# A macaron block with top-64 attention: another order in the short rows, gates first, first unit at once, value columns regrouped

## The chip, the cores and the metric

The kernel runs on one core of a Trainium2 chip. The metric is device time in microseconds (us) from start to end of one execution. A core has TensorE (PE, matrix products), VectorE (DVE), ScalarE (ACT), GpSimd (POOL) and SyncE (SP, which issues all the DMAs here). Each runs its own instructions in order; semaphores tie them together.

## The reference, cut to what matters

```python
x = x + 0.5 * ffn(layernorm(x))          # x is 2 x 1024 x 128
x = x + attention(layernorm(x))
x = x + 0.5 * ffn(layernorm(x))

# attention: 16 heads of 64, 4 memory keys and values ahead of the 1024 own ones
q, k = l2norm(x @ Wq), l2norm([mem_k, x @ Wk]);  v = [mem_v, x @ Wv]
dots = einsum('hg,bgij->bhij', W_pre_th, q @ k.T * 10)      # mix over heads
dots = where(causal, -big, dots)
dots = where(dots < top_k(dots, 64)[-1], -big, dots)        # keep 64 per row
attn = einsum('hg,bgij->bhij', W_post_th, softmax(dots))    # mix again
out  = (attn @ v) * head_scale * sigmoid(x @ Wg + bg)
return out @ Wo
# ffn: silu(gate) * up, then down; inputs and weights rounded to FP4 in blocks of 16
```

## The kernel before

`setup_weights` quantises and turns the feed-forward weights once. A hardware loop then runs over the two batch entries, each time `ffn(b, 0)`, `project`, `attention`, `ffn(b, 1)`. Each of these is a block: all engines meet at a barrier at its end.

`project` loads all weights at its start (SP, one semaphore `inputs_in` for ten DMAs) while VectorE normalises x and TensorE turns it. It then works through `tiles` of 128 rows by 1024 columns: nine pairs of a key and a value tile, the first with the memory rows added by products with 4 rows, then eight pairs of a query tile (`q`) and a gate tile (`g`). A key or query tile goes through ScalarE (square), VectorE (sum), ScalarE (root), VectorE (scaling, L492), TensorE (turning, L575) and ScalarE (copy, L522). ScalarE keeps the order square(k+1), copy(k), root(k+1). Gates get their bias on the way out; sigmoids, scaling by the head and stores to `gate_scratch` come last.

`attention` takes the queries in 16 units of 64. The scores of a unit (`scores`, L1226, on TensorE) are copied to `a_stage` by ScalarE (`stage_pair`, L1132), written to DRAM by SP and read back regrouped, so that the 128 partitions hold 8 queries times 16 heads: one step `t`. There are 128 steps. A step's rows reach `reach(t)` = 4 + 8(t+1) columns. For each step the heads are mixed (`mix`), VectorE copies the result out (`copy_mixed`) and, from step 8 on, the 64th largest value of each row is found. From mean and spread (`a_sigma`) POOL makes a first threshold; ScalarE counts what lies above it; two corrections follow (L878 and L888 on POOL, two more counts on ScalarE). What is left is a rank among the 8 nearest values: POOL's `side` and `rank` (L896, L898), VectorE's `keys` (L988), MAX8 (`a_nearest`, L1046) and a choice (`a_key`). POOL checks that each row has found one (`a_hit`, L912), TensorE sums the hits over the partitions (`sum_hits`, L1258), ScalarE copies the sum (`copy_hits`, L1168) and VectorE reads it and branches (`again_if_missed`): all 128 found, or an exact selection again. Then come the mask, the second mixing together with the turning (`turn`, L1273, `a_at_ps`), the copy to `a_attnT` (L1179) and, in the second half of each unit, the products with the values of the unit before (`values`, L1301), gate, output projection (L1315) and the addition to x.

The steps overlap: at loop step `s` VectorE shifts row group s-2, takes statistics of s, makes keys of s-3, branches and masks s-4. The order of the calls on each engine is written by hand. The POOL calls of a step are, in order: `rank_of_kth(s-3)`, `second_threshold(s-1)`, `first_threshold(s)` (makes `a_first` and `a_negstep`), `third_threshold(s-1)`, `negate_maximum(s)` and `check_key(s-3)`. The value products read one head of all 64 queries, which lies in every 16th float of a partition:

```python
steps = attnT[0:m, c, s0:s0 + G, :].rearrange("p q (i h) -> p (q i) h", h=H)
ins = te.matmul(pv_ps[64 * k:64 * k + 64, h // 2, :], v_sb[0:m, c, h * DH:(h + 1) * DH],
                steps[..., h], ...)
```

## Time and profile before

| | |
|---|---|
| median of three runs | 1965.86 us (1964.41 to 1967.84) |
| profiled execution | 1965.05 us, its span 1963.4 us |
| busy over the span | PE 70%, DVE 71%, ACT 62%, POOL 41% |
| mean granted TensorE clock | 0.79 |
| first entry: set-up, feed-forward | 0 to 25 us, 25 to 88 |
| projection | 88 to 216 |
| attention | 216 to 931 |
| second entry: projection, attention | 1061 to 1189, 1189 to some 1900 |

The granted clock is a share of 2.4 GHz; it is either 0.5 or 1.0. In rows of the timeline the start and the duration come first, then the engine and the line of kernel.py; the idle time before an instruction stands in brackets, with what ended it. SPq is a DMA issued by SP. Each fp32 product is recorded as two matmuls.

### The profile page before, as it was taken

How to read it: one execution, taken by the hardware profiler on the slowest of the kernel's cores; microseconds unless marked ns; L12 is line 12 of the kernel's file. 1: busy time of each engine (PE TensorE's matmuls, PEld its weight loads, DVE VectorE, ACT ScalarE, POOL GpSimd, SP SyncE). 2: the span in 40 equal slices, each digit the busy share in tenths (PEclk: the TensorE clock that was granted, in tenths of full speed). 3: DMA queues.
4: the chain of work that ended last, by engine and by line, in shares of the span. 5: the costliest groups of instructions: out<-in, count | busy, mean ns of one | idle time of the engine just before them, and what ended most of it. 6: DMA issues, size and time to landing. Idle time of an engine off the chain costs nothing. (4 is left out here: it accounts for less than half of the span.)

```text
span 1963.4 us, 59506 instructions
## 1 busy us (share of the span) xinstructions
PE 1372.0 (70%) x21817; PEld 913.6 (47%) x21817; DVE 1400.9 (71%) x4593; ACT 1216.0 (62%) x2769; POOL 807.4 (41%) x2223
## 2 busy tenths in 40 slices
PE   2489146677888888877443982567778888888765
PEld 1334134455555555557322441345555555556553
DVE  5736146778889998993856451567788899999847
ACT  1137345677889988873111472456778899898721
POOL 0000046666666665551000000566666766555400
PEclk9779556678889999877666795567779999988877
DMA  1102433455556666610011034334455666664100
GB/s 45 55 0 70 139 64 79 97 116 131 140 146 168 164 166 147 141 40 11 9 35 55 0 98 119 65 87 97 114 136 144 152 159 172 166 151 111 40 18 11
DMA packets 245593, 189.43 MB, mean 96 GB/s; under 512 B 117777, under 2 KB 241361, under 8 KB 245217
## 3 DMA queue, kind: packets, MB, share of 16 engines
q1 hardware_dynamic: 245216, 184.91, 38.4%
q8 instruction: 176, 2.88, 0.7%
q14 instruction: 201, 1.64, 0.3%
HBM read 94.62 MB, written 90.21 MB: 94 GB/s over the span
## 5 line engine op out<-in xcount | busy, mean ns | idle before, releaser
L870 POOL TENSOR_SCALAR a_first<-a_z_tab,a_sigma,a_mv 128x2 f32<-128x2 f32 x240 | 223.1, 929 | 260.9 <-DVE a_sigma L1062 258.1
L1301 PE MATMUL a_pv_ps<-a_attnT,v_sb 128*64 128x64 f32 (+2 forms) x5056 | 311.2, 293 | 0.7 <-ACT a_attnT_last L1179 0.7
L1301 PEld LDWEIGHTS a_pv_ps<-a_attnT,v_sb 128*64 128x64 f32 (+2 forms) x5056 | 285.3, 161 | 13.1 <-issue 4.5
L1273 PE MATMUL a_at_ps<-a_post,a_probs 64*64 64x64 f32 x10176 | 254.6, 252 | 18.0 <-ACT a_attnT L1179 14.4
L1226 PE MATMUL a_qk_ps<-kT,qT 64*64 64x257 f32 (+15 forms) x2176 | 212.4, 469 | 77.0 <-POOL a_probs L858 39.1
L1242 PE MATMUL a_mix_ps<-a_regrouped,mix_pre 64*64 64x4 f32 (+62 forms) x2064 | 209.5, 483 | 55.8 <-DMA a_regrouped<-score_scratch 51.1
L1179 ACT ACTIVATE a_attnT<-a_at_ps 128x1024 f32<-128x1024 f32 (+7 forms) x256 | 176.4, 689 | 82.3 <-PE a_at_ps L1273 81.1
L1273 PEld LDWEIGHTS a_at_ps<-a_post,a_probs 64*64 64x64 f32 x10176 | 212.4, 160 | 25.2 <-ACT a_attnT L1179 13.2
L945 DVE TENSOR_SCALAR_CACHE_REDUCE a_mixed<-a_mix_ps 128x20 f32<-128x20 f32 (+51 forms) x256 | 179.0, 699 | 46.3 <-PE a_mix_ps L1246 45.1
L1132 ACT ACTIVATE a_stage<-a_qk_ps 128x514 f32<-128x514 f32 (+15 forms) x272 | 161.7, 594 | 76.9 <-DMA score_scratch<-a_stage 41.1
L1155 ACT ACTIVATE a_unused<-a_mixed,a_negt 128x76 bf16<-128x76 f32 (+29 forms) x240 | 180.4, 752 | 44.1 <-POOL a_negt L878 42.7
L854 POOL MEMSET a_ones<- 128x1 f32 x2 | 0.2, 98 | 502.0 <-POOLq L389 502.0
L1258 PE MATMUL a_o_ps<-a_ones,a_hit 128*1 128x1 f32 x480 | 45.3, 163 | 230.0 <-POOL a_hit L912 197.2
L1009 DVE SCALAR_TENSOR_TENSOR a_probs<-a_shifted,a_kth,a_probs 128x76 f32<-128x76 f32 (+29 forms) x240 | 188.2, 784 | 5.8 <-issue 5.1
L1258 PEld LDWEIGHTS a_o_ps<-a_ones,a_hit 128*1 128x1 f32 x480 | 21.3, 81 | 362.4 <-POOL a_hit L912 307.1
L1155 ACT ACTIVATE a_unused<-a_mixed,a_first 128x76 bf16<-128x76 f32 (+29 forms) x240 | 178.9, 745 | 16.7 <-POOL a_first L870 15.7
L1163 ACT ACTIVATE a_probs<-a_mixed,a_negmax 128x12 f32<-128x12 f32 (+51 forms) x256 | 183.6, 717 | 0.0
L1046 DVE MAX8 a_nearest<-a_keys 128x8 f32<-128x76 f32 (+29 forms) x240 | 176.7, 736 | 0.2
L878 POOL TENSOR_SCALAR a_negt<-a_signs,a_negstep,a_first 128x1 f32<-128x1 f32 x240 | 117.8, 491 | 121.9 <-ACT a_unused L1155 110.3
L988 DVE TENSOR_SCALAR a_keys<-a_shifted,a_side 128x76 uint32<-128x76 uint32 (+29 forms) x240 | 120.2, 501 | 55.7 <-POOL a_rank L898 54.7
L1146 ACT ACTIVATE a_unused<-a_shifted 128x76 bf16<-128x76 f32 (+29 forms) x240 | 156.8, 653 | 0.0
L981 DVE TENSOR_SCALAR a_shifted<-a_mixed,a_negt 128x76 f32<-128x76 f32 (+29 forms) x240 | 120.8, 503 | 10.5 <-POOL a_negt L888 9.6
(155 smaller groups left out, 2596.5 us busy)
## 6 DMA issues: line engine op xcount, KB each, us to landing
score_scratch<-a_stage SPq DMA_DIRECT2D x64, 128.5 KB, 2.5
q_scratch<-p_q_out SPq DMA_DIRECT2D x32, 256.0 KB, 3.5
gate_scratch<-p_gates SPq DMA_DIRECT2D x16, 512.0 KB, 3.9
a_gate_u<-gate_scratch SPq DMA_DIRECT2D x32, 256.0 KB, 3.8
score_scratch<-a_stage SPq DMA_DIRECT2D x32, 241.0 KB, 3.6
qT<-q_scratch SPq DMA_DIRECT2D x60, 128.0 KB, 2.7
score_scratch<-a_stage SPq DMA_DIRECT2D x32, 225.0 KB, 3.2
score_scratch<-a_stage SPq DMA_DIRECT2D x32, 209.0 KB, 3.2
```

The costliest lines, as they stand in the source:

```text
L870: g.tensor_scalar(first[:, k, :], z_tab[:, t, :], cell(sigma, t), mv[:, k, 0:1], ALU.mult, ALU.subtract).then_inc(threshold[0], 1)
L945: v.tensor_scalar(mixed[:, t % MIXED, a0:a0 + 2 * n1].rearrange("p (c n) -> p c n", c=2), mix_ps[:, :, 0:n1], 1.0, GONE, ALU.mult, ALU.max ...
L1009: v.scalar_tensor_tensor(out=probs[:, t % PROBS, 0:wd], in0=compared, scalar=cell(kth, t), in1=probs[:, t % PROBS, 0:wd], op0=ALU.is_ge, o ...
L1046: nearest_made = steps.mark(v.max(nearest[:, :], near))
L1132: a.activation(out, qk_ps[:, :, 0:n], ACT.Copy).then_inc(qk_staged, 1)
L1155: a.activation(unused[:, 0:wd], mixed[:, t % MIXED, 0:wd], ACT.Sign, bias=negated, accum_out=cell(signs[:, k], t)).then_inc(counted[k], 1)
L1163: a.activation(probs[:, t % PROBS, 0:wd], mixed[:, t % MIXED, 0:wd], ACT.Exp, bias=cell(negmax, t)).then_inc(exp_ready, 1)
L1179: a.activation(kept.rearrange("p c (b r) -> p b c r", b=2), at_ps[0:m, :, 0:64 * n].rearrange("p b (c r) -> p b c r", c=n), ACT.Copy).then ...
L1226: ins = te.matmul(qk_ps[64 * c:64 * c + 64, k, 0:n], qT[64 * k:64 * k + 64, p, :], kT[64 * k:64 * k + 64, p, a0:a0 + n], start=True, stop= ...
L1242: ins = te.matmul(mix_ps[64 * b:64 * b + 64, c, 0:n], mix_pre[half_rows, :], regrouped[half_rows, t % SLOTS, b, n1 * r:n1 * r + n], start= ...
L1273: ins = te.matmul(at_ps[64 * k:64 * k + 64, b, 64 * j:64 * j + 64], probs[half_rows, t % PROBS, a0 + 64 * k:a0 + 64 * k + 64], post[half_r ...
L1301: ins = te.matmul(pv_ps[64 * k:64 * k + 64, h // 2, :], v_sb[0:m, c, h * DH:(h + 1) * DH], steps[..., h], start=(c == 0 and h < 2), stop=( ...
```

## The change

Six edits.

1. The weights of the projection are allocated ahead of the first feed-forward block and fetched by its SP program, behind x and the feed-forward weights. Those of the gates have a semaphore of their own. They are freed after the projection.
2. In `project` the eight gate tiles come first, then the queries, then keys and values. ScalarE applies bias and sigmoid in one pass out of PSUM; the scaling and the stores follow at once.
3. In `attention` the scores of unit 0 are computed in one go into two banks and copied by one instruction, into a part of `a_attnT`; TensorE no longer waits for POOL's fill of `a_probs` before them.
4. POOL's calls in a step have another order; ScalarE copies the hits before the first count, and TensorE sums them before the scores.
5. Where the row group at the branch reaches less than 600 columns, VectorE branches straight behind `keys`; if the branch is taken, it makes the keys again.
6. The columns of `mix_post` are placed so that within a step `a_attnT` holds for each head 4 neighbouring queries; the value products read runs of 4 floats.

```diff
+            def fetch(sp):
+                sp.dma_start(w["vkqg".index("g")][:, :], wg).then_inc(gate_weights_in, 16)
...
+                for kind, src in (("q", wq), ("k", wk), ("v", wv)):
+                    sp.dma_start(w["vkqg".index(kind)][:, :], src).then_inc(inputs_in, 16)
...
-                tiles = ([(kind, c, m) for c, (_, m) in enumerate(chunks(J)) for kind in "kv"]
-                         + [(kind, c, P) for c in range(NT) for kind in "qg"])
+                tiles = ([("g", c, P) for c in range(PAIRS)] + [("q", c, P) for c in range(NT)]
+                         + [(kind, c, m) for c, (_, m) in enumerate(chunks(J)) for kind in "kv"])
...
-                            a.activation(gates[:, c, :], proj[:, n % 3, :], ACT.Identity,
-                                         bias=bias[:, c:c + 1]).then_inc(g_copied, 1)
+                            act.wait_ge(gate_weights_in, 16 * 4)
+                            a.activation(gates[:, c, :], proj[:, n % 3, :], ACT.Sigmoid,
+                                         bias=bias[:, c:c + 1]).then_inc(g_sig, 1)
...
+                SHORT = 600
...
                     for s in range(T + 5):
-                        if FIRST <= s - 3 < T:
-                            rank_of_kth(s - 3)
...
+                        if FIRST <= s - 2 < T:
+                            rank_of_kth(s - 2)
...
+                        if has_old and old >= FIRST and reach(old) < SHORT:
+                            again_if_missed(old, kt)
                         if has_new:
                             steps.after(stats_made)
...
-                        if has_old and old >= FIRST:
-                            again_if_missed(old)
+                        if has_old and old >= FIRST and reach(old) >= SHORT:
+                            again_if_missed(old, T)
...
+                        if FIRST <= s - 4 < T:
+                            copy_hits(s - 4)
                         if FIRST <= s - 1 < T:
                             count(s - 1, 0)
-                        if FIRST <= s - 4 < T:
-                            copy_hits(s - 4)
...
-                                steps = attnT[0:m, c, s0:s0 + G, :].rearrange("p q (i h) -> p (q i) h", h=H)
+                                steps = attnT[0:m, c, s0:s0 + G, :].rearrange("p q (b x) -> p (q b) x", b=2)
...
-                                                steps[..., h], start=(c == 0 and h < 2),
+                                                steps[..., HALF * h:HALF * h + HALF], start=(c == 0 and h < 2),
...
-                    pe.wait_ge(zeroed, 1)
-                    for p in range(PAIRS):
-                        scores(0, p)
+                    def scores_at_once(n):
+                        for p in range(PAIRS):
+                            for c in range(2):
+                                for k in range(2):
+                                    ins = te.matmul(qk_ps[64 * c:64 * c + 64, k, n * p:n * (p + 1)],
+                                                    qT[64 * k:64 * k + 64, p, :],
+                                                    kT[64 * k:64 * k + 64, p, n * c:n * (c + 1)], start=True, stop=True)
+                        ins.then_inc(qk_ready, 1)
+                        made[0] += 1
...
+                        if FIRST <= s - 4 < T:
+                            sum_hits(s - 4)
                         if u < UNITS:
                             scores(u, p, HEAD)
-                        if FIRST <= s - 4 < T:
-                            sum_hits(s - 4)
...
-                        o = H * (i % (G // 2))
-                        sp.dma_start(dst[H * i:H * (i + 1), o:o + H], src).then_inc(mixes_in, 16)
+                        k = i % (G // 2)
+                        at = slice(H * k, H * k + H) if dst is mix_pre else slice(k, H * (G // 2), G // 2)
+                        sp.dma_start(dst[H * i:H * (i + 1), at], src).then_inc(mixes_in, 16)
```

POOL in one steady step of attention, before (`a_first` of step s opens it; `a_side` and `a_rank` belong to row group s-2):

```order
L870 TENSOR_SCALAR a_first<-a_z_tab,a_sigma,a_mv 128x2 [waits a_spread_ready]
L872 TENSOR_SCALAR a_negstep<-a_step_tab,a_sigma 128x2
L888 TENSOR_SCALAR a_negt<-a_signs,a_negstep,a_base 128x1 [waits a_counted1,a_base_ready]
L905 TENSOR_SCALAR a_negmax<-a_rowmax 128x1 [waits a_mix_copied]
L912 TENSOR_SCALAR a_hit<-a_key 128x1 [waits a_kth_ready]
L896 TENSOR_SCALAR a_side<-a_signs 128x1 [waits a_counted2]
L898 TENSOR_SCALAR a_rank<-a_signs 128x1
L878 TENSOR_SCALAR a_negt<-a_signs,a_negstep,a_first 128x1 [waits a_counted0,a_pool_step]
L881 TENSOR_SCALAR a_base<-a_negstep,a_negt 128x1 [waits a_threshold1]
```

The same engine and place, after:

```order
L888 TENSOR_SCALAR a_first<-a_z_tab,a_sigma,a_mv 128x2 [waits a_spread_ready]
L933 TENSOR_SCALAR a_hit<-a_key 128x1 [waits a_kth_ready]
L909 TENSOR_SCALAR a_negt<-a_signs,a_negstep,a_base 128x1 [waits a_counted1,a_base_ready]
L917 TENSOR_SCALAR a_side<-a_signs 128x1 [waits a_counted2]
L919 TENSOR_SCALAR a_rank<-a_signs 128x1
L892 TENSOR_SCALAR a_negstep<-a_step_tab,a_sigma 128x2
L926 TENSOR_SCALAR a_negmax<-a_rowmax 128x1 [waits a_mix_copied]
L899 TENSOR_SCALAR a_negt<-a_signs,a_negstep,a_first 128x1 [waits a_counted0,a_pool_step]
L902 TENSOR_SCALAR a_base<-a_negstep,a_negt 128x1 [waits a_threshold1]
```

`a_hit` now stands straight behind `a_first`, and `a_negstep` and `a_negmax` stand behind `a_rank` instead of before it.

VectorE in the same steps, before, from the shift to the branch (the body of the branch follows it):

```order
L981 TENSOR_SCALAR a_shifted<-a_mixed,a_negt 128x220 [waits a_threshold2,a_probs_ready]
L1035 BN_STATS a_stats<-a_mixed 128x6 [waits a_mix_copied]
L988 TENSOR_SCALAR a_keys<-a_shifted,a_side 128x212 [waits a_rank_ready]
L1043 BN_AGGR a_mv<-a_stats 128x2 [waits a_dve_step]
L1046 MAX a_nearest<-a_keys 128x8 [waits a_dve_step]
L996 TENSOR_LOAD a_hits [waits a_hits_copied]
L996 ISA x2
L997 COMPARE_AND_BRANCH
```

After, the same piece, and then what follows behind the body of the branch:

```order
L1004 TENSOR_SCALAR a_shifted<-a_mixed,a_negt 128x220 [waits a_threshold2,a_probs_ready]
L1061 BN_STATS a_stats<-a_mixed 128x6 [waits a_mix_copied]
L1011 TENSOR_SCALAR a_keys<-a_shifted,a_side 128x212 [waits a_rank_ready]
L1020 TENSOR_LOAD a_hits [waits a_hits_copied]
L1020 ISA x2
L1021 COMPARE_AND_BRANCH
```

```order
L1071 BN_AGGR a_mv<-a_stats 128x2 [waits a_dve_step]
L1074 MAX a_nearest<-a_keys 128x8 [waits a_dve_step]
L1080 TENSOR_SCALAR a_sigma<-a_mv 128x1 [waits a_dve_step]
L1084 SCALAR_TENSOR_TENSOR a_chosen,a_key<-a_rank_iota,a_rank,a_nearest 128x16 [waits a_dve_step]
L1090 TENSOR_SCALAR a_sigma<-a_sigma 128x1 [waits a_dve_step]
```

The load of the hits and the branch stand between `a_keys` and BN_AGGR; MAX comes behind them.

ScalarE in the projection after the change, from its start to the first two query tiles (before, the Sigmoid pass and its table load stood at the end, behind the last copy of `p_q_out`):

```order
L520 ACTIVATE p_std<-p_std 128x8 [waits p_var_ready]
L523 ACTIVATE p_xT<-p_turned 128x512 [waits p_xnT_ready] x2
L544 ACT_TABLE_LOAD [waits p_gate_weights_in]
L544 ACTIVATE p_gates<-p_proj,p_bias 128x1024 [waits p_proj_ready]
L544 ACTIVATE p_gates<-p_proj,p_bias 128x1024 [waits p_gate_weights_in,p_proj_ready] x7
L550 ACTIVATE p_sq<-p_proj 128x1024 [waits p_proj_ready]
L554 ACT_TABLE_LOAD
L554 ACTIVATE p_nrm<-p_ss 128x16 [waits p_ss_ready]
L550 ACTIVATE p_sq<-p_proj 128x1024 [waits p_proj_ready]
L536 ACTIVATE p_q_out<-p_turned 128x1024 [waits p_turned_ready]
```

The gate tiles go straight from `p_proj` to their sigmoid ahead of all squares, with a table load before and one behind.

## Rows read from the trace of the kernel before

**Rows 1.** Busy time by stretch: us, PE, PEld, DVE, ACT, POOL, clock, DMA, GB/s.

```profile
276.00:560.00 284.00, 211.93 (x3762) 144.19 (x3762) 216.35 (x1009) 203.54 (x617) 190.43 (x556) 0.72 0.48 112
560.00:906.00 346.00, 282.93 (x5866) 195.91 (x5858) 309.30 (x912) 295.40 (x561) 198.38 (x496) 0.89 0.53 131
772.00:779.20 7.20, 7.20 (x177) 5.48 (x171) 6.28 (x18) 6.06 (x11) 3.98 (x10) 1.00 0.64 155
```

**Rows 2.** Timeline of one short step: start, duration, engine, line, what, idle before.

```profile
357.36 0.15 DVE L1052 TENSOR_SCALAR a_sigma<-a_mv 128x1 uint32<-128x1 uint32 x1 [0.83 <-DVE a_nearest L1046]
...
357.83 0.63 POOL L870 TENSOR_SCALAR a_first<-a_z_tab,a_sigma,a_mv 128x2 f32<-128x2 f32 x1 [1.16 <-DVE a_sigma L1062]
...
358.45 0.29 POOL L872 TENSOR_SCALAR a_negstep<-a_step_tab,a_sigma 128x2 f32<-128x2 f32 x1
...
359.18 0.45 POOL L905 TENSOR_SCALAR a_negmax<-a_rowmax 128x1 f32<-128x1 f32 x1
...
360.40 0.35 DVE L988 TENSOR_SCALAR a_keys<-a_shifted,a_side 128x244 uint32<-128x244 uint32 x1 [0.53 <-POOL a_rank L898]
...
360.79 0.42 DVE L1046 MAX8 a_nearest<-a_keys 128x8 f32<-128x244 f32 x1
...
361.64 0.15 DVE L1052 TENSOR_SCALAR a_sigma<-a_mv 128x1 uint32<-128x1 uint32 x1 [0.44 <-DVE a_nearest L1046]
```

**Rows 3.** Who waited for whom, 276 to 560 us, VectorE: us, times, longest.

```profile
DVE a_sigma L1052 <- DVE a_nearest L1046: 28.8, 57, 1.0
DVE a_keys L988 <- POOL a_rank L898: 20.7, 44, 0.6
```

**Rows 4.** Timeline, start of the first projection.

```profile
95.10 0.60 ACT L509 ACTIVATE p_xT<-p_turned 128x512 f32<-128x512 f32 x1 [0.26 <-PE p_turned L552]
...
106.63 2.07 PE L591 MATMUL p_proj<-p_wk,p_xT 128*128 128x512 f32 x2 [11.56 <-DMA p_hscale<-in_head_scale_dram]
```

**Rows 5.** Timeline of one query tile of the first projection.

```profile
175.76 1.09 PE L575 MATMUL p_turned<-ident,p_rows_n 128*128 128x128 f32 x8
...
176.79 1.22 DVE L483 TENSOR_REDUCE p_ss<-p_sq 128x16 f32<-128x1024 f32 x1 [1.09 <-ACT p_sq L536]
176.89 1.02 ACT L522 ACTIVATE p_q_out<-p_turned 128x1024 f32<-128x1024 f32 x1
...
178.05 0.22 ACT L540 ACTIVATE p_nrm<-p_ss 128x16 f32<-128x16 f32 x1
...
178.41 1.88 PE L591 MATMUL p_proj<-p_wq,p_xT 128*128 128x512 f32 x4
...
178.79 1.22 DVE L492 SCALAR_TENSOR_TENSOR p_rows_n<-p_proj,p_rnrm 128x1024 f32<-128x1024 f32 x1
```

**Rows 6.** Busy time, first projection, columns as in rows 1.

```profile
106.70:122.60 15.90, 15.90 (x16) 3.92 (x16) 2.87 (x4) 1.24 (x2) 0.00 (x0) 0.50 0.00 0
...
127.00:199.00 72.00, 70.12 (x257) 34.63 (x255) 45.88 (x64) 51.22 (x64) 0.00 (x0) 1.00 0.21 54
```

**Rows 7.** Timeline, end of the first projection and start of attention.

```profile
200.04 1.28 ACT L545 ACT_TABLE_LOAD   x1
...
215.93 0.34 SPq L782 DMA_DIRECT2D a_z_tab<-in_z_table_dram  x1
```

**Rows 8.** Timeline, first and last step of unit 0 before the score write.

```profile
218.57 0.44 PE L1226 MATMUL a_qk_ps<-kT,qT 64*64 64x34 f32 x8 [19.60 <-POOL a_probs L858]
...
225.00 1.27 SPq L835 DMA_DIRECT2D score_scratch<-a_stage  x2
```

**Rows 9.** Value products (L1301) alone, last unit: us, PE, PEld busy, clock, DMA.

```profile
910.20:914.80 4.60, 4.60 (x82) 4.60 (x84) 0.50 0.01 4
915.80:924.80 9.00, 9.00 (x162) 8.90 (x158) 1.00 0.01 2
```

**Rows 10.** Timeline, the last unit of the first entry.

```profile
910.11 14.84 PE L1301 MATMUL a_pv_ps<-a_attnT,v_sb 128*64 128x64 f32 x256 [0.37 <-ACT a_attnT_last L1179]
...
924.88 2.14 PE L1301 MATMUL a_pv_ps<-a_attnT_last,v_sb 4*64 4x64 f32 x32
```

More of the change, by code:

```diff
@@ L541, in _ @@
                     copy_turned(len(normed) - 1)
-                    act.wait_ge(g_copied, PAIRS)
-                    for p in range(PAIRS):
-                        a.activation(gates[:, p, :], gates[:, p, :], ACT.Sigmoid).then_inc(g_sig, 1)
                 @block.tensor
@@ L834, in _ @@
                         rows = s_dram[0, :, :, 0:width[0]].rearrange("q h (c n) -> c q h n", c=2)
[L835 removed]
+                        sp.dma_start(rows[c], stage_first[64 * c:64 * c + 64]).then_inc(first_written, 16)
                     for t in range(SLOTS - 1):
@@ L1000, in again_if_missed @@
                             v.tensor_copy(shifted[:, t % SHIFTED, 0:wd], mixed[:, t % MIXED, 0:wd])
+                            if kt < T:
+                                flip(keys[:, 0:reach(kt)], shifted[:, kt % SHIFTED, 0:reach(kt)], kt)
                             v.drain()
@@ L1121, in stage_pair @@
                     def stage_pair(u, p, part=EVERY):
-                        if part.start is None and u == 1 and p < 2:
-                            act.wait_ge(first_written, 32)
-                        elif part.start is None and u >= 1:
+                        if part.start is None and (u > 1 or p >= 2):
                             act.wait_ge(written[p % 2], 32 * (4 * (u - 1) + rounds[u] * (p // 2)))
@@ L1352, in macaron_kernel @@
                 w_o = sb(kv, "w_o", [P, PAIRS, D])
-                project(b, kT, v_sb, qT, w_o)
+                with ExitStack() as weights:
+                    inputs, fetch = project_inputs(weights, w_o)
+                    ffn(b, 0, fetch)
+                    project(b, kT, v_sb, qT, w_o, inputs)
                 attention(b, kT, v_sb, qT, w_o)
```

114 lines of the change are left out of this document (64 added, 50 removed).

## The prediction

> **What bounds the kernel now.** I read the busy time of each engine in stretches first, then the timeline at the edges of the stages, and last who waited for whom. The 1963.4 us span is two equal halves (one batch entry each) of feed-forward, projection, attention, feed-forward, after a set-up of some 25 us. Two stretches of the first attention are in [rows 1]. In the first, with short rows, no engine is full: VectorE is busy 216.35 of 284 us, so it idles 68 us, and TensorE 212. In the second it is busy 309.30 of 346 us and idles 37: there it is the bound, with TensorE (283) and ScalarE (295) close behind. In the third, one step of the long rows, TensorE is busy for the whole 7.20 us and VectorE only 6.28.
>
> What bounds a short step is a ring [rows 2]. VectorE begins `sigma` (L1052 at 357.36) and ends it with L1062. POOL makes `first` (357.83, 0.63), `negstep` (0.29), a threshold (L888), `negmax` (0.45), the hit, then `side` and `rank`. Only now can VectorE make `keys` (360.40, after 0.53 idle for `rank`), take the eight nearest (360.79), and pass the branch: `sigma` of the next step starts at 361.64, 0.85 after the start of MAX8, though MAX8 takes 0.42. One turn, from 357.36 to 361.64, is 4.28 us. By [rows 3] the wait for `rank` is 20.7 us in 44 places of the short stretch and the gap at the branch 28.8 in 57.
>
> **Projection.** TensorE idles 11.56 us for the weights before its first product [rows 4]; 0.7 of that is the copy of the turned rows (0.60) with its hand-over, needed anyway, so early weights give 10.9. The early fetch itself (2.6 MB on SP's queue) is issued behind x and the two feed-forward weights, and no engine touches it in the 60 us of feed-forward: nothing. Next, the gates. A query tile now goes round rows, turning, copy, root, rows [rows 5]: turning starts at 175.76 (1.09), the copy at 176.89 (1.02), the root at 178.05, the scaling ends at 178.79 + 1.22 = 180.01, and the next turning starts with it. That is a ring of 4.3 us in which TensorE has 0.9 to 1.1 of turning and 1.9 of queries, so a gate tile (another 1.7 to 1.9) rides for nothing. Taken out and put first, the gates shorten no query tile. They cost their own time: 32 matmul records. The row in [rows 6] gives 15.90 us for 16 at granted clock 0.50 (1.2 GHz), 0.99 each; at 1.00 (2.4 GHz) four take at most 1.88 [rows 5]. From a cold start I count 4 to 7 slow ones and the rest at 0.44: 15 to 18 us, and take 17; all slow would be 32.
>
> The end of the old stage goes: from the table load at 200.04 to the first instruction of attention at 215.93 [rows 7] are 15.9 us of sigmoids, scaling and gate stores. The new stage ends in a copy of 4 columns and a barrier, some 2 us. The sigmoids now come straight out of the gate tiles under TensorE's 1.7 us. The two slow tiles with memory rows (16 of their 20 records are the 15.90 us row) now run at full clock. New place by place: gates 95.8 to 112.8; first query tile 1.9 + 1.0 + 1.2 + 0.2 + 0.5 + 1.2 and 0.6 of hand-over, 119.4; 16 more tiles at 4.38, 189.5; 2 for the memory rows; 2 for the end: 193.5 against 215.93. **Projection: -22 each**, between -7 (all gates slow) and -25. One more table load per batch (Sqrt, Sigmoid, Sqrt) lies under the first square's reduction, 1.28 against 1.22.
>
> The Trainium skill, ScalarE: Activation LUTs, What ACT_TABLE_LOAD costs, gives about 2.66 us for a switch with its drain, where the row shows 1.28; by that the extra load would show for 1.4 us, twice, and the estimate would be 3 us more.
>
> **Opening of attention.** Eight pairs of unit 0 are now scored and copied one by one, after POOL's fill: 218.57 to 225.00, and only then does SP write them [rows 8]. At once: 64 records behind each other, 1 to 3 us from 216.0, one copy of 544 columns at 0.6 (1024 take 1.02), two query loads on SP at 0.6 each in front. The write starts at about 219. **-6 each** (-4.5 to -6.5); the rest of the opening is a DMA chain and only shifts.
>
> **Short rows** (reach below 600, 66 of 120 steps with thresholds). In POOL's new order `negstep` and `negmax` (0.29 + 0.45 = 0.74) no longer stand before `rank`. VectorE can use 0.53 of it, its idle time there; the rest is its own work. Bound from above: the 20.7 us wait for `rank`. Against it the branch: it followed MAX8, whose 0.42 ran under the 0.85; now it follows `keys` (0.35), so 0.1 more shows, 60 times, 6 us. The hit is checked earlier, TensorE sums it before the scores, ScalarE copies it before the first count: the count is then late by up to 0.8 us, but its reader (L878) is itself queued behind the moved `negmax`, so nobody waits; queued behind ScalarE's wait are that count and the staging. 20.7 - 6 is 15; I take **-14 each**, since steps in which TensorE is full give less, between +3 (the wait returns elsewhere) and -22.
>
> **The value products.** The order of columns within a step changes from (row, head) to (head, row): each product reads runs of 4 floats instead of one in 16. The windows in [rows 9] show them at two clocks: 82 records in 4.60 us at 0.50, 56 ns each, and 162 in 9.00 at 1.00, again 56. Every other product here halves (0.99 to 0.44), these do not. Something other than the array's clock holds them. I take 30 ns at full clock (0.44 x 56 is 25, no gain 56). The writes (`a_attnT`) keep their shape, so nothing is paid elsewhere. The last unit: 14.84 + 2.14 us for 288 records [rows 10], alone on the path, the first 5 us at the lower clock: 90 x 56 + 198 x 30 = 11: **-5.5 each** (0 to -8). In **long rows** TensorE-full steps like 772 to 779.2, with 64 such records, free 1.7 us each where VectorE idles 0.9; the late hits go too. Of 37 idle us I take **-10 each** (0 to -20), VectorE being the floor.
>
> The Trainium skill, SBUF — State Buffer, note under Door 1: The DMA port swizzle, says that SBUF is read in lines of 16 bytes and each access that crosses to a new line pays. By that rule runs of 4 floats are free and the 30 ns stand; without it the pace might stay, which is a rival below.
>
> Set-up: `mix_post` is now scattered in single floats, 8 small DMAs beside 12 us of VectorE work: 0 to +3 once.
>
> **Sum.** 22 + 6 + 14 + 10 + 5.5 = 57.5, twice: 115. The profiled execution took 1965.05 (the median is 0.8 above): 1850.
>
> **Rivals.** (a) The rows give nothing: the ring only moves its wait from `rank` to the hit or the branch. For it: the gap at the branch is the larger of the two waits and stays. Against: VectorE idles 0.53 for `rank` itself. Without 14 and 10: 1898. (b) The clock falls in the query part, where TensorE now has 2.8 us of work in 4.3 instead of 97% [rows 6]. A tile would cost 4 x 0.99 and turning at twice 0.95, 5.9 instead of 4.3, 8 times: +13 each, 1876. (c) The value products are held by their weight loads: without 5.5 and half of the 10, 1871. (d) Slower: TensorE and ScalarE now stand at the head of a step until the hit is there. When value products (2 us) are still running, the sum comes late, so do the scores, the first count, both later thresholds, and the ring grows by what the products last over. It must add 115 / 240 = 0.48 us to every step of both entries before the kernel is slower; with +0.7 it is 2018. Against it: a hit is ready some 1 us after `sigma`, and half of the steps have no value products.
>
> **Chances.** Forecast 0.73, (a) 0.11, (b) 0.08, (c) 0.05, (d) 0.03. The stage edges (33.5 each) are almost certain and alone give 1898. With the bounds of the terms, 8 in 10 lie between 1815 and 1900. A measurement can tell 0.2% from no change; faster by more 0.96, within 0.01, slower 0.03.
>
> **What would show it.** Right: first gate product within 1 us of the copy of the turned rows; TensorE at clock 1.00 through the projection, in about 98 us instead of 128; score write 3 us into attention; `keys` no longer waiting for `rank` and a step near 3.9 us at 240 columns; value records at 30 ns at full clock; last unit 11 us. Wrong: ScalarE or TensorE waiting for the hit with VectorE idle as long as before, gates at 0.99, or value records still at 56.

## The result, and the profile after

The changed kernel takes 1810.7 us (median of four runs, 1802.61 to 1825.9), beside 1965.1 for the kernel before: ratio 0.922, 95% interval 0.915 to 0.929. The forecast of 1850 had the direction, but the time lies below its low end of 1815: the gain is 154 us, not 115. The profiled execution took 1805.08 us, 160 less than the one before.

I compare five stages, each measured in the trace of the one profiled execution, between the starts of two instructions: projection (first statistics of `p_stats` to the issue of `a_z_tab`), opening (to the first score write), short rows (VectorE's mask of step 0 to that of step 72), long rows (to the mask of step 127) and last unit (to the first `f_stats`). The stretch between the score write and the mask of step 0, some 25 us, is nearly the same before and after.

| us, entry 1 / entry 2 | before | after | difference | forecast |
|---|---|---|---|---|
| projection | 128.1 / 127.6 | 103.3 / 106.2 | -24.8 / -21.4 | -22 |
| opening | 9.1 / 9.0 | 3.8 / 3.2 | -5.3 / -5.8 | -6 |
| short rows | 322.4 / 321.5 | 288.4 / 287.8 | **-34.0 / -33.7** | -14 |
| long rows | 332.3 / 328.6 | 322.4 / 320.0 | -9.9 / -8.6 | -10 |
| last unit | 26.9 / 26.0 | 17.1 / 17.1 | -9.8 / -8.9 | -5.5 |

Three of the five came as priced. The short rows gave more than twice their term: 39.7 of the 45 us by which the gain of the profiled execution exceeds 115 are theirs. Set-up, which edit 6 might have made up to 3 us longer, shows no more than the 0.5 us by which the first projection starts later (88.4 for 87.9).

How far a single stage can be trusted, two comparisons of equal code show. The version with late weights below has the changed kernel's attention, and its short rows are 285.6 / 286.9, its long rows 322.1 / 323.2: up to 3 us apart. The projection of this code takes 102.5 to 107.7 us over all the versions below. The kernel before took 1960.3 to 1965.3 us beside the four groups of experiments, so medians from different groups carry some 5 us.

The edges first. Timeline of the changed kernel: start of the projection, a query tile, start of attention.

```profile
95.64 0.60 ACT L523 ACTIVATE p_xT<-p_turned 128x512 f32<-128x512 f32 x1 [0.26 <-PE p_turned L562]
96.26 1.28 ACT L544 ACT_TABLE_LOAD   x1
96.34 4.60 PE L597 MATMUL p_proj<-p_xT,p_wg 128*128 128x512 f32 x5 [0.73 <-issue]
...
118.64 1.09 PE L585 MATMUL p_turned<-ident,p_rows_n 128*128 128x128 f32 x8 [2.68 <-DVE p_rows_n L510]
...
122.71 1.09 PE L585 MATMUL p_turned<-ident,p_rows_n 128*128 128x128 f32 x8 [1.26 <-DVE p_rows_n L510]
...
191.68 0.35 SPq L800 DMA_DIRECT2D a_z_tab<-in_z_table_dram  x1
...
191.72 1.14 PE L1353 MATMUL a_qk_ps<-kT,qT 64*64 64x34 f32 x64 [0.54 <-PEq L417]
...
192.92 0.63 ACT L1210 ACTIVATE a_attnT<-a_qk_ps 128x544 f32<-128x544 f32 x1 [1.50 <-PE a_qk_ps L1353]
...
195.43 1.25 SPq L853 DMA_DIRECT2D score_scratch<-a_attnT  x2
```

TensorE idles 0.73 us for its first product where it idled 11.56 [rows 4]. A query tile turns in 4.07 us (118.64 to 122.71). The score write leaves 3.75 us into attention; it was 9.1 [rows 7, 8].

Busy time of the changed kernel by stretch, columns as in rows 1: gates, then queries, keys and values; the steps of attention that [rows 1] shows for before.

```profile
96.00:113.00 17.00, 16.66 (x34) 7.40 (x35) 5.27 (x7) 9.76 (x10) 0.00 (x0) 0.86 0.44 182
113.00:197.00 84.00, 67.48 (x311) 32.87 (x309) 48.86 (x69) 48.12 (x63) 2.58 (x18) 0.98 0.28 77
```

```profile
246.20:499.40 253.20, 185.84 (x3766) 136.40 (x3770) 212.60 (x1013) 201.77 (x622) 184.87 (x559) 0.76 0.53 126
...
704.20:710.60 6.40, 5.48 (x162) 3.79 (x165) 6.00 (x18) 6.27 (x13) 4.18 (x10) 1.00 0.69 163
```

The clock is 0.98 over the queries, keys and values of the first entry. In the second it falls to 0.50 twice for 3.4 us among the keys, and the stage is 2.9 us longer. In the short rows the same steps take 253.2 us instead of 284, with nearly the same work on VectorE (212.60 against 216.35): it idles 41 us instead of 68. In a long step with the same 64 value records, also at full clock, TensorE has 5.48 us of work in 6.40, where it was full for 7.20 (one row group further than in [rows 1]). TensorE is not free everywhere: from 697.6 to 704.2 us, at a clock of 0.74, it is busy for all of the 6.60.

One short step of the changed kernel, the one that [rows 2] shows of before:

```profile
316.30 0.14 DVE L1080 TENSOR_SCALAR a_sigma<-a_mv 128x1 uint32<-128x1 uint32 x1
...
316.83 0.63 POOL L888 TENSOR_SCALAR a_first<-a_z_tab,a_sigma,a_mv 128x2 f32<-128x2 f32 x1 [0.39 <-DVE a_sigma L1090]
...
317.42 0.23 POOL L933 TENSOR_SCALAR a_hit<-a_key 128x1 f32<-128x1 f32 x1
...
318.33 0.19 POOL L919 TENSOR_SCALAR a_rank<-a_signs 128x1 f32<-128x1 f32 x1
318.34 0.42 DVE L1061 BATCH_NORM_STATS2 a_stats<-a_mixed 128x6 f32<-128x256 f32 x1
...
318.62 0.29 POOL L892 TENSOR_SCALAR a_negstep<-a_step_tab,a_sigma 128x2 f32<-128x2 f32 x1
318.68 0.38 DVE L1011 TENSOR_SCALAR a_keys<-a_shifted,a_side 128x244 uint32<-128x244 uint32 x1
...
318.89 0.31 POOL L926 TENSOR_SCALAR a_negmax<-a_rowmax 128x1 f32<-128x1 f32 x1
...
319.40 0.18 DVE L1071 BATCH_NORM_AGGREGATE a_mv<-a_stats 128x2 f32<-128x6 f32 x1 [0.34 <-DVE a_keys L1011]
319.50 0.38 DVE L1074 MAX8 a_nearest<-a_keys 128x8 f32<-128x244 f32 x1
...
319.84 0.15 DVE L1080 TENSOR_SCALAR a_sigma<-a_mv 128x1 uint32<-128x1 uint32 x1
```

The turn is 3.54 us (316.30 to 319.84) where it was 4.28. `rank` ends at 318.52, ahead of the end of BN_STATS at 318.76, so `keys` has no wait: it starts 0.08 before its predecessor has ended. In this step the only gap left is that of the branch. Waits of VectorE, and then of TensorE, in the changed kernel, 246.2 to 499.4 us:

```profile
DVE a_mv L1071 <- DVE a_keys L1011: 25.8, 47, 1.0
DVE x_sb L1130 <- PE a_o_ps L1345: 6.5, 6, 2.0
...
DVE a_keys L1011 <- POOL a_rank L919: 1.9, 2, 1.2
```

```profile
PE a_o_ps L1288 <- issue: 45.5, 29, 2.5
PE a_o_ps L1288 <- POOL a_hit L933: 13.6, 15, 1.9
```

The wait for `rank`, 20.7 us in 44 places in [rows 3], is 1.9 in 2; the gap at the branch stays about what it was. TensorE stands ahead of the sum of the hits for 59 us by its two rows (issue: the profile shows no other releaser).

### The profile page after: what moved, and what is told of

Same layout as the page of the kernel before. It is cut to its first block and busy times, and to the rows that moved or that the text cites. A ratio compares the mean times of both kernels' runs of the same rounds, so it can differ in the third digit from the quotient of the medians.

```text
span 1803.4 us, 59500 instructions
## 1 busy us (share of the span) xinstructions
PE 1220.5 (68%) x21817; PEld 828.9 (46%) x21817; DVE 1390.1 (77%) x4593; ACT 1189.5 (66%) x2741; POOL 813.3 (45%) x2223
## 5 line engine op out<-in xcount | busy, mean ns | idle before, releaser
L888 POOL TENSOR_SCALAR a_first<-a_z_tab,a_sigma,a_mv 128x2 f32<-128x2 f32 x240 | 215.5, 898 | 137.5 <-DVE a_sigma L1090 137.1
L1303 PE MATMUL a_at_ps<-a_post,a_probs 64*64 64x64 f32 x10176 | 258.4, 255 | 26.5 <-ACT a_attnT L1203 25.0
L1272 PE MATMUL a_mix_ps<-a_regrouped,mix_pre 64*64 64x4 f32 (+62 forms) x2064 | 202.7, 468 | 79.5 <-DMA a_regrouped<-score_scratch 64.2
L1256 PE MATMUL a_qk_ps<-kT,qT 64*64 64x257 f32 (+14 forms) x2048 | 208.0, 484 | 35.4 <-ACT a_stage L1156 26.5
L1303 PEld LDWEIGHTS a_at_ps<-a_post,a_probs 64*64 64x64 f32 x10176 | 216.1, 162 | 33.6 <-ACT a_attnT L1203 23.7
L1156 ACT ACTIVATE a_stage<-a_qk_ps 128x514 f32<-128x514 f32 (+14 forms) x256 | 156.4, 611 | 65.2 <-DMA score_scratch<-a_stage 36.4
L1331 PE MATMUL a_pv_ps<-a_attnT,v_sb 128*64 128x64 f32 (+2 forms) x5056 | 196.1, 241 | 0.8 <-ACT a_attnT_last L1203 0.7
L1331 PEld LDWEIGHTS a_pv_ps<-a_attnT,v_sb 128*64 128x64 f32 (+2 forms) x5056 | 180.1, 154 | 13.3 <-issue 4.1
L1272 PEld LDWEIGHTS a_mix_ps<-a_regrouped,mix_pre 64*64 64x64 f32 x2064 | 87.0, 165 | 153.2 <-DMA a_regrouped<-score_scratch 87.6
L899 POOL TENSOR_SCALAR a_negt<-a_signs,a_negstep,a_first 128x1 f32<-128x1 f32 x240 | 96.1, 400 | 95.0 <-ACT a_unused L1179 93.2
```

Of the source, the lines that this page charges most:

```text
L888: g.tensor_scalar(first[:, k, :], z_tab[:, t, :], cell(sigma, t), mv[:, k, 0:1], ALU.mult, ALU.subtract).then_inc(threshold[0], 1)
L1156: a.activation(stage[:, p % 2, 2 * n * r:2 * n * (r + 1)].rearrange("p (k n) -> p k n", k=2), qk_ps[:, :, 0:n], ACT.Copy).then_inc(qk_stag ...
L1256: ins = te.matmul(qk_ps[64 * c:64 * c + 64, k, 0:n], qT[64 * k:64 * k + 64, p, :], kT[64 * k:64 * k + 64, p, a0:a0 + n], start=True, stop= ...
L1272: ins = te.matmul(mix_ps[64 * b:64 * b + 64, c, 0:n], mix_pre[half_rows, :], regrouped[half_rows, t % SLOTS, b, n1 * r:n1 * r + n], start= ...
L1303: ins = te.matmul(at_ps[64 * k:64 * k + 64, b, 64 * j:64 * j + 64], probs[half_rows, t % PROBS, a0 + 64 * k:a0 + 64 * k + 64], post[half_r ...
```

## The experiments

The stage lengths are measured as above; "short" and "long" are given for both entries. None of the edits changes what is computed, except where the text says so.

**Order or values?** Edit 6 alone undone:

```diff
...
-                                                steps[..., HALF * h:HALF * h + HALF], ...
+                                                steps[..., h], ...
...
-                        at = slice(H * k, H * k + H) if dst is mix_pre else slice(k, H * (G // 2), G // 2)
+                        at = slice(H * k, H * k + H)
```

> The changed kernel with edit 6 alone undone: the value products read every 16th float again. In question: the first entry's short rows went from 322.4 to 288.4 us, 34 where I had forecast 14. Theory O (order: the 34 come from POOL's order, the early hits and the early branch): short rows 290 to 295 us, long rows 327 to 332 instead of 322.4, last unit 26.5 instead of 17.1; 2 x (4 + 7 + 9.5) = 41 over the changed kernel's 1811, so about 1852. Theory V (values: TensorE is what the short steps with value products wait for, and the contiguous reads freed it): short rows 304 to 310, long rows 330 or more; 2 x (19 + 9 + 9.5) = 75, so about 1886.

Measured 1852.3 us (1850.4 to 1858.9), short 291.3 / 291.6, long 332.3 / 331.3, last unit 27.7 / 27.7: theory O. Its counterpart, the kernel before with edit 6 alone:

> The kernel before with edit 6 alone. Theory O: short rows 318 to 321 us instead of 322.4, long rows 326 (from 332.3), last unit 17 (from 26.9): 1965 - 2 x (3 + 6 + 9.5) = 1928. Theory V: short rows 302 to 306: 1965 - 2 x (18 + 7 + 9.5) = 1896. The value products alone should run at about 30 ns a record at full clock in the last unit.

Measured 1933.9 (1925.9 to 1938.9), short 321.7 / 323.6, long 321.6 / 321.5, last unit 20.3 / 20.3. By these two pairs the values give the short rows -2 to 4 us, the long ones 7 to 11, and the last unit 5.7 to 6.6 in the old kernel and 10.6 in the changed one, where they also ran at full clock from the start. Timelines of the last unit: contiguous in the changed kernel, and then strided.

```profile
836.92 7.68 PE L1331 MATMUL a_pv_ps<-a_attnT,v_sb 128*64 128x64 f32 x256 [0.37 <-ACT a_attnT_last L1203]
...
844.54 1.15 PE L1331 MATMUL a_pv_ps<-a_attnT_last,v_sb 4*64 4x64 f32 x32
```

```profile
848.40 14.97 PE L1331 MATMUL a_pv_ps<-a_attnT,v_sb 128*64 128x64 f32 x256 [0.36 <-ACT a_attnT_last L1203]
...
863.31 2.01 PE L1331 MATMUL a_pv_ps<-a_attnT_last,v_sb 4*64 4x64 f32 x32
```

Now edits 4 and 5 undone, edit 6 kept:

> The changed kernel with edits 4 and 5 undone (POOL's order, hits after the count and after the scores, branch behind MAX8 everywhere); edit 6 stays. Theory O: short rows 312 to 319 us instead of 288.4 (25 to 30 of the 34 are lost), long rows 324, so about 1811 + 2 x 29 = 1869. Theory V: short rows 300 to 305, the 14 of my forecast lost and the rest kept, so about 1811 + 2 x 16 = 1843.

Measured 1873.5 (1868.6 to 1877.1), short 322.9 / 323.1, long 318.5 / 319.8. All 34 us of the short rows are in edits 4 and 5.

**Which part of the order?** POOL's order alone put back:

```diff
+rank_of_kth(s-3)
 second_threshold(s-1)
 first_threshold(s)
-check_key(s-3)
+scale_steps(s)
 third_threshold(s-1)
-rank_of_kth(s-2)
-scale_steps(s)
 negate_maximum(s)
+check_key(s-3)
```

> The changed kernel with POOL's calls alone in the old order; early hits, early branch and edit 6 stay. If POOL's order carries the short rows (the way my forecast had it): short rows 303 us or more, and the wait of keys for rank back at some 20 us between 236 and 520 us; 1811 + 2 x 15 = 1841. If the branch and the hits carry them: short rows 292 or less, about 1818. If the old order collides with the early branch (the hit is made last, just when VectorE now wants its sum first): short rows 320 or more, 1875.

Measured 1912.1 (1909.1 to 1915.4), short 331.8 / 333.7, long 329.3 / 325.2: the collision, which is worse than undoing both edits. It shows at the branch: between 236 and 520 us VectorE idles 35.4 us there, against 28.6 in the old order (edits 4 and 5 undone), and about as long as there for `rank` (22.0 and 21.2).

The branch, the hits and both:

```diff
-                SHORT = 600
+                SHORT = 0
```

> The changed kernel with edit 5 undone: the branch stands behind MAX8 in all steps; POOL's order, early hits and edit 6 stay. My forecast's account charged the early branch 0.1 us a step, 6 in all: then the short rows shrink from 288.4 to 282 us here, 1811 - 2 x 6 = 1799. The count over VectorE's 60 short steps says otherwise (non-overlapped work fell by 4.4 us and the gap at the branch by 1.6 with the early branch): then 292 to 295, about 1811 + 2 x 6 = 1823.

```diff
-                SHORT = 600
+                SHORT = 2000
```

> The changed kernel with the early branch in all steps, so in long rows too. If what the early branch saves is a fixed piece per step (the first half of the square root hidden behind the next instruction's start), long rows go from 322.4 to 316 to 320 us and the kernel to some 1803. If in long rows the hits come too late for the early place (the sum on TensorE stands behind value products, TensorE being full), VectorE waits and long rows take 330 to 345: 1830 to 1855.

```diff
-                        if FIRST <= s - 4 < T:
-                            copy_hits(s - 4)
                         if FIRST <= s - 1 < T:
                             count(s - 1, 0)
+                        if FIRST <= s - 4 < T:
+                            copy_hits(s - 4)
...
-                        if FIRST <= s - 4 < T:
-                            sum_hits(s - 4)
                         if u < UNITS:
                             scores(u, p, HEAD)
+                        if FIRST <= s - 4 < T:
+                            sum_hits(s - 4)
```

> The changed kernel with the hits' sum behind the scores again and their copy behind the first count; POOL's order and the early branch stay. If the early hits are only there to feed the early branch: hits land at 2.8 us after the add instead of 1.9, keys ends at 2.7, so VectorE waits about 0.4 to 0.6 us more in each short step: short rows 310 to 322, about 1811 + 2 x 28 = 1867. If the hits were never near the branch (POOL makes them early now): short rows 288 to 292, about 1814.

Both of the last two edits (hits late, SHORT = 0), so that only POOL's new order is left:

> The changed kernel with POOL's new order alone: hits late, branch behind MAX8, edit 6 kept. If POOL's order alone carries the short rows (keys no longer waits for rank, 0.46 us a step, and hits at 2.8 are still before the end of MAX8 at 3.1): short rows 290 to 297 us, about 1811 + 2 x 5 = 1821. If it needs the early hits and branch beside it (the wait only moves from rank to the hits, my rival a): 305 to 322, 1845 to 1875.

| | us (range) | short | long |
|---|---|---|---|
| changed kernel | 1810.7 (1802.6 to 1825.9) | 288.4 / 287.8 | 322.4 / 320.0 |
| branch late | 1810.6 (1808.2 to 1815.6) | 292.1 / 293.2 | 320.7 / 317.2 |
| branch early everywhere | 1818.4 (1812.5 to 1822.6) | 290.1 / 290.6 | 317.9 / 320.5 |
| hits late, branch early | 1810.5 (1809.3 to 1811.1) | 295.4 / 293.6 | 315.6 / 317.5 |
| POOL's order alone | 1804.1 (1797.5 to 1807.3) | 288.8 / 287.7 | 315.4 / 316.2 |

POOL's order alone gives the whole 34. By the stages, with early hits the early branch is worth 4 to 5 us of short rows, though the whole kernel shows nothing of it (1810.6 and 1810.7); with late hits it costs 6 to 7. My expectation of 310 to 322 for hits late was far too dear. The early hits cost the long rows 1 to 7. Beside POOL's order the other edits to the rows add up to no gain. That version, 1804.1, has the ratio 0.9185 (0.9157 to 0.9213): its interval lies within that of the changed kernel, so neither is shown to be the faster, and this one has less in it.

**Which of POOL's moves?** From POOL's order alone, hit last or `rank` last:

```diff
 first_threshold(s)
-check_key(s-3)
 third_threshold(s-1)
 rank_of_kth(s-2)
 scale_steps(s)
 negate_maximum(s)
+check_key(s-3)
```

> Starting from the version with POOL's new order alone (hits late, branch behind MAX8; short rows 288.8 us, 1804): POOL's hit goes back to the end of the step, behind negmax; rank stays ahead of negstep and negmax. Theory R (only the wait of keys for rank counted; by my forecast that is all the order gives): short rows stay at 289 to 293, 1804 to 1812. Theory H (the early hit is worth something of its own, since TensorE stands at sum_hits for it, 42.7 us between 236 and 520 us, with scores and value products queued behind): short rows 300 to 310, 1827 to 1847. By a count of places: the wait for rank is 20 of the 34, the rest is the wait of the addition to x for TensorE (7), of the shift (2) and overlap (4).

```diff
 check_key(s-3)
+scale_steps(s)
 third_threshold(s-1)
-rank_of_kth(s-2)
-scale_steps(s)
 negate_maximum(s)
+rank_of_kth(s-2)
```

> The same start; here the hit stays straight behind the first threshold, while rank goes back behind negstep and negmax. Theory R: short rows 309 us or more (20 of the 34 lost), 1845 or more. Theory H: the hit alone keeps half of the gain or more: short rows 298 to 305, 1824 to 1838.

Measured: hit last 1994.2 us (1992.6 to 2001.0), short 335.6 / 338.0, long 363.1 / 369.9, slower than the kernel before; its ratio is 1.018 (1.016 to 1.021). `rank` last 1869.3 (1866.5 to 1873.7), short 323.0 / 321.4, which is the old order's time. Both theories fall: neither move has a share of its own; each alone gives nothing or less, and both together 34 us. With the hit last, `side` and `rank` also pass it, so it comes later than in the old order, where it stood ahead of them. Waits of VectorE in the version with the hit last, in its whole run, and a step of it:

```profile
DVE a_sigma L1080 <- issue: 78.7, 53, 2.0
DVE a_sigma L1080 <- ACT a_hits L1192: 68.2, 53, 1.7
DVE a_sigma L1080 <- DVE a_nearest L1074: 66.0, 106, 1.0
```

```profile
332.45 0.42 DVE L1074 MAX8 a_nearest<-a_keys 128x8 f32<-128x244 f32 x1
332.54 0.23 POOL L933 TENSOR_SCALAR a_hit<-a_key 128x1 f32<-128x1 f32 x1
...
332.82 0.19 PE L1288 MATMUL a_o_ps<-a_ones,a_hit 128*1 128x1 f32 x2 [3.05 <-POOL a_hit L933]
...
333.05 0.16 ACT L1192 ACTIVATE a_hits<-a_o_ps 1x1 int32<-1x1 f32 x1 [1.36 <-PE a_o_ps L1288]
...
334.09 0.15 DVE L1080 TENSOR_SCALAR a_sigma<-a_mv 128x1 uint32<-128x1 uint32 x1 [1.22 <-ACT a_hits L1192]
```

In the short rows `keys` hardly waits for `rank` any more (1.3 us between 245.9 and 543.9), and here VectorE then idles 1.22 us for the hits. Next, VectorE in the old order, 250.4 to 534.8 us, and with `rank` last, 248 to 534 us:

```profile
DVE a_sigma L1079 <- DVE a_nearest L1073: 27.9, 56, 1.0
DVE a_keys L1010 <- POOL a_rank L919: 20.9, 44, 0.7
DVE x_sb L1129 <- PE a_o_ps L1344: 9.3, 6, 2.0
DVE a_shifted L1003 <- POOL a_negt L909: 4.2, 19, 0.3
```

```profile
DVE a_sigma L1080 <- DVE a_nearest L1074: 32.0, 56, 1.0
DVE a_keys L1011 <- POOL a_rank L919: 13.8, 39, 0.5
DVE a_shifted L1004 <- POOL a_negt L909: 10.3, 34, 0.5
DVE x_sb L1130 <- PE a_o_ps L1345: 3.6, 6, 1.0
```

The wait for `rank` shrinks from 20.9 to 13.8, and that of the addition to x for TensorE from 9.3 to 3.6. Against them, the wait of the shift for the third threshold grows from 4.2 to 10.3, since the early hit and `negstep` now both stand before that threshold, and the gap at the branch grows by 5 (27.9 to 32.0, and 1.1 to 2.1 more for which no releaser shows).

**How late may the hit be?** The hit behind the third threshold, behind `rank`, behind `negstep`:

```diff
-check_key(s-3)
 third_threshold(s-1)
+check_key(s-3)
```

> Starting from POOL's new order alone (1804 us, short rows 288.8, the hits copied 2.10 us after the add and the end of MAX8 at 3.1): POOL's hit stands one call later, behind the third threshold, 0.34 us. Deadline theory (a ring over hit, sum, copy and branch that closes only when the hits land behind MAX8): the copy lands at 2.4, still in time, and the third threshold and the shift come 0.2 earlier: short rows 283 to 289, 1790 to 1804. Place theory (every call in front of the hit costs its time, since TensorE stands for it with the scores behind it): plus 0.2 to 0.3 us a step, short rows 301 to 306, about 1835.

```diff
-check_key(s-3)
 third_threshold(s-1)
 rank_of_kth(s-2)
+check_key(s-3)
```

> The hit stands behind rank, three calls later than in the changed kernel (threshold 0.34, side and rank 0.4), so it starts after ScalarE's third count is read. Deadline theory: the copy lands at about 2.8, near the end of MAX8: short rows 288 to 296, 1803 to 1820. Place theory: plus 0.7 a step: short rows 325 or more, long rows longer too, 1880 or more.

```diff
-check_key(s-3)
 third_threshold(s-1)
 rank_of_kth(s-2)
 scale_steps(s)
+check_key(s-3)
```

> The hit stands behind negstep, one call ahead of negmax. With the hit behind negmax as well the step took 4.80 us against 4.02 and the kernel 1994. Deadline theory: the copy lands at about 3.1, at or just behind the end of MAX8: short rows 296 to 312, 1820 to 1870. Place theory: nearly the price of the last place, short rows 328 to 334, 1930 to 1980.

Means over steps 12 to 71 of the first entry, in us after the end of the second `sigma` instruction:

| hit stands | hits copied | MAX8 ends | next `sigma` starts | step | kernel |
|---|---|---|---|---|---|
| old order (edits 4 and 5 undone) | 2.75 | 3.71 | 4.19 | 4.57 | 1873.5 |
| behind `first` | 2.10 | 3.15 | 3.64 | 4.02 | 1804.1 |
| behind the third threshold | 2.23 | 3.18 | 3.69 | 4.08 | 1805.9 |
| behind `rank` | 2.78 | 3.23 | 3.94 | 4.31 | 1846.6 |
| behind `negstep` | 3.11 | 3.27 | 4.18 | 4.56 | 1907.0 |
| last | 3.39 | 3.29 | 4.42 | 4.80 | 1994.2 |

There is a deadline. On average `sigma` starts 0.5 after MAX8, or 1.0 to 1.2 after the copy of the hits, whichever is later. So with `rank` early, hits copied by about 2.6 (3.64 less 1.0 to 1.1, an estimate) cost nothing, and later ones cost nearly in full (3.11 to 3.39, 0.28 more: 0.24 a step). The old order had its hits at 2.75 and paid nothing for it, since its MAX8 ended only at 3.71. The place theory falls: one call later costs 0.06. The deadline theory has the shape, but came out dearer than I had it, 1847 and 1907 for at most 1820 and 1870: I had set the deadline by the end of MAX8, and the load and the branch need the hits half a us ahead of it.

The long rows follow the same path and hold more than half of what the last move costs (22 and 32 of the 87 us between `negstep` and last). Over steps 76 to 123 of the first entry the hits are copied 3.63, 4.43 and 5.13 us after `sigma` with the hit behind `first`, behind `negstep` and last, and the next `sigma` starts at 5.22, 5.69 and 6.17.

A rival is the clock, whose mean is lower in the slower versions (0.81 in the profile with POOL's order alone, 0.78 in those of the old order and of the hit last). It does not carry the difference. Taking only steps 12 to 71 of both entries that ran wholly at one clock in both profiles, the old order takes 0.53 us a step more than POOL's new one at full clock (16 steps) and 0.48 at half (34 steps); the hit last takes 0.58 (19) and 0.70 (36) more. The hit behind `rank` costs 0.03 at full clock (24 steps) and 0.29 at half (32): at which side of the deadline it lands goes with the clock.

**What is the branch worth?** From POOL's order alone (SHORT = 0), no load and no branch in short rows; the exact selection is left out there.

```diff
-                        if has_old and old >= FIRST and reach(old) >= SHORT:
+                        if has_old and old >= FIRST and reach(old) >= 600:
```

> The same start; in steps that reach below 600 columns VectorE neither loads the hits nor branches, so the exact selection is left out there. It prices the branch. If the short step is now VectorE's own chain (work plus the 0.48 us gap at the branch, 29.5 us in 60 steps), the gap goes and half of the root overlaps what is before it (5 us): short rows 255 to 262, 1804 - 2 x 30 = 1744. If another engine's ring is just behind (POOL's thresholds and ScalarE's counts take 3.9 us of a 4.0 us step), short rows 280 to 287, 1790 to 1800.

Measured 1771.8 (1766.6 to 1772.5), short 274.3 / 276.2. Of 29.5 us of gaps 12 to 15 are gained: waits of VectorE for `rank`, for the third threshold and for TensorE's output products come in their place. From this I infer that the rings through POOL and TensorE lie some 0.2 us a step behind VectorE's own.

**What do early weights give?** The fetch issued at the start of the projection, gates' weights still first:

```diff
-                    ffn(b, 0, fetch)
+                    ffn(b, 0)
...
                 def _(sp):
+                    fetch(sp)
                     for p in range(PAIRS):
```

> The changed kernel with the weights of the projection fetched at its start again, the gates' weights first. If early weights give the 10.9 us of my forecast: projection 114 us each instead of 103 to 106, 1811 + 2 x 10.9 = 1833. If putting the gates first already hides most of it (their weights are 0.5 of 2.6 MB and have a semaphore of their own): projection 107 to 110, about 1817.

Measured 1821.8 (1818.8 to 1834.1); projection 116.3 in the first entry and 110.5 in the second, against 103.3 and 106.2. The loss is 13 and 4, on average 8.6. First products of the two entries:

```profile
103.88 2.93 PE L598 MATMUL p_proj<-p_xT,p_wg 128*128 128x512 f32 x3 [9.00 <-DMA p_hscale<-in_head_scale_dram]
...
1004.26 11.98 PE L598 MATMUL p_proj<-p_xT,p_wg 128*128 128x512 f32 x24 [8.77 <-DMA p_hscale<-in_head_scale_dram]
```

TensorE idles 9.00 and 8.77 us where the changed kernel has 0.73 in both entries, so the early fetch gives 8.3 and 8.0 us. What TensorE waits for there is not the gates' weights but the head scales on the same semaphore: in the first entry the weights, issued at 87.60, land after 3.7 us, and the two small DMAs of `p_hscale` behind them after 11.9. The 8.3 and 8.0 are less than the 10.9 of the forecast, which had no gates in front. That the losses are 13 and 4 goes with the clock: with late weights it falls to 0.50 three times for 3.4 us in the first entry, once among the queries and twice among the keys, and never again in the second; in the changed kernel it is the second entry that has two such stretches. What else the projection gains, by the gates in front and by the shorter end, was not tested by itself.

## Why the prediction was right, and where it was wrong

**Projection, -22: right in sum, with terms that were off and cancel.** The first product starts 0.1 us behind the copy of the turned rows (95.64 + 0.60, then 96.34). The gates take 16.2 us (96.34 to 112.52; forecast 17), with the low clock for the first five records. The table load lies under the reduction. Two terms were wrong. "The gates shorten no query tile": they did. A query tile takes 4.07, where the tiles of the old stage took 4.45 on average and the sum had 4.38. And the first key tile with its memory rows costs more than the 2 us it had: from scaling to scaling the two turns beside it are 5.41 and 6.96 us, 3.5 more than two ordinary ones.

The Trainium skill's 2.66 us for a table switch with its drain (ScalarE: Activation LUTs, What ACT_TABLE_LOAD costs) does not show here: the load is a row of 1.28 us, as before, the square in front of it ends 0.02 us ahead, and the root starts 0.02 us behind its end (115.32 + 1.28, then 116.62). The measured times decide.

**Opening, -6: right** (-5.3 / -5.8).

**Short rows, -14: this is the step that failed,** a term that was mis-sized: it measured -34. Its working was "bound from above: the 20.7 us wait for `rank`", less 6 for the branch. The bound was the mistake. Going from the old order (edits 4 and 5 undone) to POOL's new one, VectorE's 60 steps from 12 to 71 shrink from 274.2 to 241.3 us. By its gaps and work:

| VectorE, us in 60 steps | old order | POOL's new order | gained |
|---|---|---|---|
| gap before `keys` (for `rank`) | 21.1 | 1.1 | 20.0 |
| gap before the addition to x (for TensorE) | 9.4 | 2.3 | 7.1 |
| gap before the shift (third threshold) | 4.4 | 2.4 | 2.0 |
| time of `keys` not under its predecessor | 22.3 | 18.2 | 4.1 |
| gap at the branch | 28.5 | 29.5 | -1.0 |
| the rest | | | 0.7 |

The term itself was there (20.0 of 20.7), but it was no upper bound: other waits shrank with it. The early hit, which I had filed under its cost alone, also lets TensorE go on sooner. Waits of TensorE for it in the old order (250.4 to 534.8 us), and in POOL's new order (248.0 to 499.1):

```profile
PE a_o_ps L1287 <- POOL a_hit L933: 82.7, 48, 3.0
```

```profile
PE a_o_ps L1288 <- POOL a_hit L933: 39.8, 42, 2.0
```

TensorE's other waits grow meanwhile, from 1.4 to 20.4 us, as it now waits for data instead. With the early hit the output products come sooner: moved alone, with `rank` last, it takes the wait of the addition from 9.3 to 3.6 us, and with `rank` early but the hit last that wait is 13.4. So most of the 7.1 belongs to the early hit; its path through TensorE was not isolated. And an instruction that no longer waits starts 0.07 us before its predecessor's end (4.1 in 60). That the two moves need each other the table of the hit's places shows: with `rank` early MAX8 ends 0.4 to 0.6 us sooner, and the hits of the old place are then too late for it.

The 6 us charged to the branch had the wrong sign as the kernel stands: by the stages the early branch gains 4 to 5 with early hits, where the first half of the root starts under MAX8 (319.84, with MAX8 ending at 319.88) and no longer behind a gap. With late hits it costs 6 to 7.

**Value products: right,** with 28 ns a record at full clock where I took 30, and at half clock 50 where I had left 56. Windows of the value products alone in the last unit, in the version with POOL's order alone: us, busy time of PE and PEld, clock, DMA share, GB/s.

```profile
831.00:834.00 3.00, 3.00 (x60) 3.00 (x60) 0.50 0.00 0
836.00:840.00 4.00, 4.00 (x144) 4.00 (x142) 1.00 0.01 4
```

The runs of 4 floats doubled the pace at full clock and moved it by a tenth at half clock (56 to 50 [rows 9]). By the rule of 16-byte lines in the Trainium skill (SBUF — State Buffer, note under Door 1: The DMA port swizzle) reads that stay in a line are free; the 56 and 28 ns at full clock agree.

**Last unit, -5.5: mechanism right, size off in the profiled run.** There it is 17.1 us, beyond the bound of -8, because the 288 records ran at full clock from the start (8.8 us). With the low clock at the start, as forecast, they take 11.0 (edit 6 alone; POOL's order alone), the 11 of the forecast, and the stage 19.5 to 20.3. What decides the clock there was not found, so the size beyond the forecast is chance.

**Long rows, -10: right as a sum, for a reason that is half right.** Edit 6 gives 7 to 11 and POOL's order 3 to 4 more. "The late hits go too" was wrong: the early hits cost 1 to 7 there (4 on average over both entries, with either branch). That goes with ScalarE's first count, which ends 0.7 us a step later in the changed kernel than with POOL's order alone (4.16 against 3.46 after the second `sigma`, steps 76 to 123 of the first entry).

**Rivals.** (a), the ring only moves its wait, did not happen in the changed kernel, but is what happens with one of POOL's two moves alone. (b): not among the queries of the changed kernel; the short falls among the keys cost the second entry 2.9 us, not 13. (c): records at 28 ns, no. (d): it exists, but small. With the late branch the early hits cost 3 to 5 us in short rows and 1 to 5 in long ones, some 0.06 us a step (0.03 by the medians, 1810.6 and 1804.1), far from the 0.48 that it needed.

## What to carry to other kernels

In a ring over several engines, one wait's idle time is not an upper bound of what a new order gives: list every instruction that the reordered queue releases, with those waiting for each, and price the sum of moves, since one of two moves can be worth nothing or less without the other. For every flag that a branch reads, work out a deadline (in the short rows here MAX8's end less 0.5 us) and keep its producers ahead of it, at the lower clock too. Reads of an operand in short contiguous runs instead of single strided elements are worth a try wherever a product's pace does not follow the clock.

## What was not expected of the hardware

- Moving one POOL instruction of 0.23 us, the hit, from behind `first` to behind `negmax` takes the kernel from 1804 to 1994 us, with no change in work.
- The path from the copied hits to VectorE's next instruction behind the branch takes 1.0 to 1.2 us on average where the hits are late, and never less than 0.85, while the branch alone shows as 0.5 behind MAX8 in short rows.
- Strided value reads ran at 56 ns at either clock; contiguous ones at 50 ns at half clock and 28 at full.
- The 288 value records of the last unit ran at full clock from the start, 8.8 us, in both entries of the changed kernel and of the one with late weights, and in one entry of the one with POOL's old order; in the other profiles with edit 6 the granted clock is 0.50 at first, and they take 10.5 to 11.2 us. What decides it was not found.
